# A two-layer graph attention kernel: weight rows through one partition and TensorE, root table early, centring interleaved with the weight products

### Which function is being tuned?

```python
h = maximum(layernorm(x), 0)                    # x: 4096 x 128 f32
H = h @ W_fc + b_fc                             # layer 0
scores = (H @ w_att[:d])[:, None] + (H @ w_att[d:])[None, :] + b_att
x = x + softmax(where(adj > 0, scores, -1e9)) @ H     # adj: 4096 x 4096 int32
h = maximum(layernorm(x), 0)
h = (h @ W).reshape(N, 4, 32)                   # layer 1, four heads
e = leaky_relu(h @ a1 [:, None] + h @ a2 [None, :], 0.2)
o = softmax(where(adj > 0, e, -9e15)) @ h
x = x + gamma * (o - mean(o)) * rsqrt(var(o) + 1e-5) + beta
```

### What does the change do?

The five vectors go by one-row transfers into one partition (`weight_rows`). TensorE multiplies them with a row of ones, which writes them to all partitions of two PSUM banks, and ScalarE copies them from there to where they were loaded before. `W` has a semaphore of its own, and SyncE's wait for six loads now covers `W_fc` and the five vectors. ScalarE runs a one-column root before it waits for the vectors, and makes the first mask before the root of the variances instead of after it. VectorE centres blocks 0 and 1 ahead of the first weight product, blocks 2 and 3 ahead of its sum, and all its blocks ahead of the products for the bias; the products for `W` move behind the scaling of step 6. TensorE waits for `wx0` only before its first projection. (The declarations of semaphores are left out.)

```diff
@@ -105,6 +105,8 @@
         raw0 = part(arena_b, 18432, [NB, 6], f32)
         att_row = part(arena_b, 19200, [2 * D], f32)
         a1_row = part(arena_b, 20224, [2 * DH], f32)
+        ROW_ATT, ROW_FC, ROW_BETA, ROW_A1, ROW_B = 0, 2 * D, 3 * D, 4 * D, 4 * D + 2 * DH
+        weight_rows = part(arena_a, 36864, [640], f32)[0:1, :]
 
         by_att = [part(arena_b, 20480 + n * 1024, [2, D], f32) for n in range(2)]
         by_a1 = part(arena_b, 22528, [2, HEADS, DH], f32)
@@ -186,6 +188,7 @@
         ps_p2 = [ps_p, ps[:, 5 * BANK:5 * BANK + 2 * E1].rearrange("p (k c) -> p k c", k=2)]
         hT2 = [hT[:, :, :], cent[:, :, :]]
         ps_si = [ps[0:HEADS * GB, at:at + P] for at in (6 * BANK + 2 * D, 2 * BANK)]
+        ps_rows = [ps[:, 2 * BANK:2 * BANK + 4 * D], ps[:, 3 * BANK:3 * BANK + 2 * DH + 1]]
         ps_colsum = ps[:, 6 * BANK + P:6 * BANK + P + D]
         ps_acc = ps[:, :].rearrange("p (b c) -> p b c", c=BANK)
 
@@ -526,7 +534,7 @@
                     pool.wait_ge(x1_stored[v], 16 * (s // 2 + 1))
                     pool.dma_start(flat(xb[:, v]), x_v[:, s + 2]).then_inc(xb_in[v], 16)
 
-            pool.wait_ge(beta_in, 16)
+            pool.wait_ge(rows_made, 5)
             for s in range(2):
                 pool.dma_start(flat(xb[:, s]), x_v[:, s]).then_inc(xb_in[s], 16)
             for s in range(NT):
@@ -579,12 +587,10 @@
         @block.scalar
         def _(act):
             act.dma_start(wx0[:, 0:D], w_fc).then_inc(w_in, 16)
-            act.dma_start(wx1[:, 0:D], w1).then_inc(w_in, 16)
-            act.dma_start(att_row, w_att.partition_broadcast(P)).then_inc(w_in, 16)
-            act.dma_start(a1_row, a1.rearrange("n o -> (n o)").partition_broadcast(P)).then_inc(w_in, 16)
-            act.dma_start(bias0[:, 0:D], b_fc.partition_broadcast(P)).then_inc(w_in, 16)
-            act.dma_start(batt[:, :], b_att.partition_broadcast(P)).then_inc(w_in, 16)
-            act.dma_start(bet, beta.partition_broadcast(P)).then_inc(beta_in, 16)
+            for at, n, vector in ((ROW_ATT, 2 * D, w_att), (ROW_FC, D, b_fc), (ROW_BETA, D, beta),
+                                  (ROW_A1, 2 * DH, a1.rearrange("n o -> (n o)")), (ROW_B, 1, b_att)):
+                act.dma_start(weight_rows[:, at:at + n], vector.partition_broadcast(1)).then_inc(w_in, 16)
+            act.dma_start(wx1[:, 0:D], w1).then_inc(w1_in, 16)
 
             act.wait_ge(consts, 5)
 
@@ -604,9 +610,15 @@
                 nc.scalar.activation(mask[0], stage[0], ACT.Sign, bias=neg_half[:, :],
                                      saturate=False).then_inc(masked_act, 1)
 
+            nc.scalar.activation(columns[:, 6:7], eps[:, :], ACT.Sqrt).then_inc(sqrt_table, 1)
+            act.wait_ge(rows_spread, 2)
+            for to, of in ((att_row, ps_rows[0][:, 0:2 * D]), (bias0[:, 0:D], ps_rows[0][:, 2 * D:3 * D]),
+                           (bet, ps_rows[0][:, 3 * D:4 * D]), (a1_row, ps_rows[1][:, 0:2 * DH]),
+                           (batt, ps_rows[1][:, 2 * DH:2 * DH + 1])):
+                nc.scalar.activation(to, of, ACT.Copy).then_inc(rows_made, 1)
+            compare(0)
             act.wait_ge(aggr_made, 7)
             nc.scalar.activation(std[:, :], mv[:, :, 1], ACT.Sqrt, bias=eps[:, :]).then_inc(std0_made, 1)
-            compare(0)
 
             def copy_turned(t, u, free):
                 act.wait_ge(cent_T, t + 1)
@@ -811,30 +823,31 @@
             dve.wait_ge(aggr_made, 7)
             nc.vector.tensor_scalar(neg_mean, mv[:, :, 0], -1.0, None, ALU.mult).then_inc(neg_mean_made, 1)
 
-            dve.wait_ge(w_in, 16 * 6)
-            dve.wait_ge(consts, 5)
-            att = att_row.rearrange("p (k d) -> p k d", k=2)
-            for to, w in zip(by_att, (wx0, bias0)):
-                nc.vector.tensor_tensor(to, w[:, 0:D].unsqueeze(1).to_broadcast([P, 2, D]), att, ALU.mult)\
-                    .then_inc(wx_products, 1)
-            nc.vector.tensor_tensor(
-                by_a1, wx1[:, 0:D].rearrange("p (h d) -> p h d", d=DH).unsqueeze(1).to_broadcast([P, 2, HEADS, DH]),
-                a1_row.rearrange("p (k d) -> p k d", k=2).unsqueeze(2).to_broadcast([P, 2, HEADS, DH]),
-                ALU.mult).then_inc(wx_products, 1)
-            dve.wait_ge(wx_products, 3)
-            nc.vector.tensor_reduce(wx0[:, D:E0], by_att[0], AX, ALU.add)
-            nc.vector.tensor_reduce(bias0[:, D:E0], by_att[1], AX, ALU.add)
-            nc.vector.tensor_reduce(wx1[:, D:E1].rearrange("p (k h) -> p k h", k=2), by_a1, AX, ALU.add)\
-                .then_inc(wx_made, 1)
-            for t in range(NT // 2):
+            def centre(t):
                 for B in (2 * t, 2 * t + 1):
                     last = nc.vector.tensor_scalar(xin[:, B, :], xin[:, B, :], mv[:, B, 0:1], 0.0,
                                                    ALU.subtract, ALU.max)
                 last.then_inc(cent_made, 2)
+
+            centre(0)
+            dve.wait_ge(w_in, 16 * 6)
+            dve.wait_ge(rows_made, 5)
+            att = att_row.rearrange("p (k d) -> p k d", k=2)
+            nc.vector.tensor_tensor(by_att[0], wx0[:, 0:D].unsqueeze(1).to_broadcast([P, 2, D]), att, ALU.mult)\
+                .then_inc(wx_products, 1)
+            centre(1)
+            dve.wait_ge(wx_products, 1)
+            nc.vector.tensor_reduce(wx0[:, D:E0], by_att[0], AX, ALU.add).then_inc(wx_made, 1)
+            for t in range(2, NT // 2):
+                centre(t)
+            nc.vector.tensor_tensor(by_att[1], bias0[:, 0:D].unsqueeze(1).to_broadcast([P, 2, D]), att, ALU.mult)\
+                .then_inc(wx_products, 1)
+            dve.wait_ge(wx_products, 2)
+            nc.vector.tensor_reduce(bias0[:, D:E0], by_att[1], AX, ALU.add).then_inc(bias_made, 1)
             dve.wait_ge(std0_made, 1)
             nc.vector.reciprocal(rstd[:, :], std[:, :]).then_inc(rstd0_made, 1)
             dve.wait_ge(rstd0_made, 1)
-            dve.wait_ge(wx_made, 1)
+            dve.wait_ge(bias_made, 1)
 
             def compare(t, q):
 
@@ -853,8 +866,20 @@
 
 
             first_block = {1: 1, 3: 2, 5: 3}
+            def score_weights():
+                dve.wait_ge(w1_in, 16)
+                nc.vector.tensor_tensor(
+                    by_a1, wx1[:, 0:D].rearrange("p (h d) -> p h d", d=DH).unsqueeze(1).to_broadcast([P, 2, HEADS, DH]),
+                    a1_row.rearrange("p (k d) -> p k d", k=2).unsqueeze(2).to_broadcast([P, 2, HEADS, DH]),
+                    ALU.mult).then_inc(wx_products, 1)
+                dve.wait_ge(wx_products, 3)
+                nc.vector.tensor_reduce(wx1[:, D:E1].rearrange("p (k h) -> p k h", k=2), by_a1, AX, ALU.add)\
+                    .then_inc(wx1_made, 1)
+
             for t in range(NT):
                 scaled(t, t % 2)
+                if t == 6:
+                    score_weights()
                 if t % 2 and t // 2 in first_block:
                     compare(0, first_block[t // 2])
             dve.wait_ge(h0_made, NT)
@@ -1412,11 +1437,16 @@
                     last.then_inc(transposed, 1)
 
 
-            pe.wait_ge(wx_made, 1)
+            pe.wait_ge(w_in, 16 * 6)
+            for to, at, n in ((ps_rows[0], 0, 4 * D), (ps_rows[1], ROW_A1, 2 * DH + 1)):
+                nc.tensor.matmul(to, ones[0:1, :], weight_rows[:, at:at + n], start=True, stop=True)\
+                    .then_inc(rows_spread, 1)
             for t in range(NT + 1):
                 if t < NT:
                     flip(t, t % 2, lambda k: xin[:, 2 * t + k, :], t - 1)
                 if t > 0:
+                    if t == 1:
+                        pe.wait_ge(wx_made, 1)
                     if t > 2:
                         pe.wait_ge(h0_made, t - 2)
                     project(t - 1, (t - 1) % 2, wx0, E0)
@@ -1460,6 +1490,7 @@
                     pe.wait_ge(h1_made, 2 * s)
                 else:
                     pe.wait_ge(h0_made, NT)
+                    pe.wait_ge(wx1_made, 1)
                 project(NT + s, 0, wx1, E1)
 
             def turn_si(g):
```

More of the change, by code:

```diff
@@ L283, in gnn_two_layers @@
         o_x1 = [sem(f"o_x1_{k}") for k in range(2)]
-        beta_in = sem("beta_in")
+        w1_in = sem("w1_in")
+        rows_spread = sem("rows_spread")
+        rows_made = sem("rows_made")
+        sqrt_table = sem("sqrt_table")
+        bias_made = sem("bias_made")
+        wx1_made = sem("wx1_made")
         x1_beta = sem("x1_beta")
```

### Where does the old version spend its time?

One profiled execution on the slowest core, in us unless ns is written; L12 is line 12 of the kernel. 1 busy time (PEld: TensorE's weight loads), 2 busy tenths in 40 slices (PEclk: granted clock), 3 DMA queues, 4 the chain that ended last, 5 costly groups with the idle time before them and its releaser, 6 DMA issues.

```text
span 672.3 us, 22434 instructions
## 1 busy us (share of the span) xinstructions
PE 611.2 (91%) x9998; PEld 531.5 (79%) x9998; DVE 552.7 (82%) x950; ACT 503.4 (75%) x446; POOL 169.1 (25%) x216
## 2 busy tenths in 40 slices
PE   0799999999999995799999999999999999999980
PEld 0775666666666663799999999999999999999970
DVE  4886765654665567998999999999999999999987
ACT  0785554555464558699899999799998899997942
POOL 1000022211322223221432333332324223412220
PEclk9999999999999997899999999999999999999995
DMA  6875699899899710686786884895895877868863
GB/s 220 338 277 208 230 421 385 317 350 365 318 336 344 278 64 24 155 162 132 179 169 157 157 166 122 159 191 127 168 180 129 166 151 170 167 140 175 169 156 105
DMA packets 31711, 138.31 MB, mean 206 GB/s; under 512 B 3840, under 2 KB 8832, under 8 KB 22144
## 3 DMA queue, kind: packets, MB, share of 16 engines
q0 software_dynamic: 15360, 54.53, 41.3%
q1 hardware_dynamic: 15248, 81.93, 32.2%
q10 hardware_dynamic: 1008, 0.43, 0.3%
HBM read 82.28 MB, written 4.26 MB: 129 GB/s over the span
## 4 chain that ended last, share of the span: by engine, by line
PE 59%; DVE 23%; ACT 8%; DMA 4%; issue 4%; SPq 0%; DVEq 0%; ACTq 0%
PE ps L1530 29%; PE ps L1452 23%; DVE arena_a L935 5%; ACT arena_a L698 4%; PE ps L1410 4%; DMA arena_a<-adjT 3%; DVE arena_a L925 2%; DVE arena_b L1132 2%; PE ps L1394 2%; ACT arena_b L698 2%; DMA arena_b<-in_x_dram 2%; DVE arena_b L935 1%; DVE arena_b L1120 1%; DVE cent_hT L1198 1%; DVE arena_a L1120 1%
## 5 line engine op out<-in xcount | busy, mean ns | idle before, releaser
L1530 PE MATMUL ps<-arena_b,arena_a 128*128 128x99 bf16 x6144 | 290.1, 208 | 9.6 <-DVE arena_a L935 4.4
L1530 PEld LDWEIGHTS ps<-arena_b,arena_a 128*128 128x128 fp8e4 x6144 | 279.9, 98 | 13.8 <-issue 5.5
L698 ACT ACTIVATE arena_a<-arena_a,nsj 128x2048 int8<-128x2048 f32 x130 | 249.7, 1992 | 15.2 <-PE ps L1530 15.1
L1452 PE MATMUL ps<-arena_b,adjT 128*128 128x388 bf16 x1024 | 174.4, 327 | 1.5 <-DVE arena_b L898 1.5
L1452 PEld LDWEIGHTS ps<-arena_b,adjT 128*128 128x128 fp8e4 x1024 | 99.0, 97 | 67.8 <-issue 1.8
L596 ACT ACTIVATE adjT<-ps 128x1024 uint16<-128x1024 uint16 x64 | 62.4, 1020 | 92.8 <-PE ps L1410 92.7
L935 DVE TENSOR_TENSOR arena_a<-arena_a,adjT 128x1024 uint32<-128x1024 uint32 x96 | 116.9, 1228 | 12.2 <-ACT arena_a L698 7.3
L543 POOL DMA_DIRECT2D arena_a<-adjT x80 | 78.2, 978 | 136.4 <-PE ps L1530 136.4
L1530 PE MATMUL ps<-arena_b 128*128 128x99 bf16 x2048 | 101.0, 207 | 1.6 <-issue 1.2
L1530 PEld LDWEIGHTS ps<-arena_b 128*128 128x128 fp8e4 x2048 | 94.3, 97 | 2.3 <-issue 1.7
L698 ACT ACTIVATE arena_b<-arena_a,nsj 128x2048 int8<-128x2048 f32 x48 | 92.4, 1991 | 0.0
(11 more groups left out here) (161 smaller groups left out, 477.6 us busy)
## 6 DMA issues: line engine op xcount, KB each, us to landing
arena_a<-in_adj_dram SPq DMA_DIRECT2D x64, 1024.0 KB, 7.3
arena_a<-adjT POOLq DMA_DIRECT2D x80, 512.0 KB, 6.2
arena_a<-si_rows SPq DMA_DIRECT2D x8, 1024.0 KB, 4.5
arena_b<-adjT POOLq DMA_DIRECT2D x16, 512.0 KB, 5.5
arena_b<-in_x_dram SPq DMA_DIRECT2D x4, 512.0 KB, 7.6
arena_b<-in_x_dram POOLq DMA_DIRECT2D x16, 128.0 KB, 6.2
x_rows<-arena_b POOLq DMA_DIRECT2D x16, 128.0 KB, 2.8
arena_a<-x_rows SPq DMA_DIRECT2D x2, 1024.0 KB, 5.8
```

The costliest lines, as they stand in the source:

```text
L698: return nc.scalar.activation(unit_i8[slot(u)][:, :, p], srow[g], ACT.Sign, scale=-1.0, bias=nsj[:, h, 2 * n + p:2 * n + p + 1])
L1452: last = nc.tensor.matmul(ps_l0[s % 2][B % 2], adj_f8[:, J // 2, B * P:(B + 1) * P, J % 2], v0[:, J, :], start=(J == 0), stop=(J == NB - 1))
L1530: return nc.tensor.matmul(ps_acc[:, n // 2, at:at + W1], unit_f8[slot(u)][:, n * P:(n + 1) * P, p], v1[:, group].rearrange("q s c -> q (s ...
```

### How long did it take before?

| | |
|---|---|
| median of 3 runs | 674.35 us |
| the profiled execution's own time | 674.07 us |
| its span | 672.3 us |
| TensorE busy (matrix products) | 611.2 us (91%) |
| VectorE busy | 552.7 us (82%) |
| ScalarE busy | 503.4 us (75%) |
| GpSimd busy | 169.1 us (25%) |
| last weight vector on SyncE's wait list | ends a wait of 9.6 us; first adjacency load issued at 12.61 us |
| weight products on VectorE (L818 to L827) | 16.43 to 18.55 us |
| centring on VectorE (L831, 16 blocks) | 18.55 to 21.76 us |
| root of the variances on ScalarE (L608) | 17.68 us, 0.32 us long |
| centring on ScalarE begins (L621) | 19.81 us |
| first transposition on TensorE (L1388) | 19.16 us |
| first and last scaling into `hx` (L849) | 22.18 and 38.00 us |

### What did the forecast say?

The first 38 us were taken as bound by the chain from x transfers through VectorE's statistics to ScalarE and TensorE, then layer 0 by TensorE. 2.8 + 1.7 = 4.5 us of 674.35 gave 669.8 us, range 666.5 to 673.3 us.

### What happened to the run time?

New time over old: 0.9943, so faster.

The changed kernel takes 670.77 us (median of 4 runs, 670.36 to 671.04), the kernel before, run beside it, 674.75 us (672.95 to 675.8). The ratio is 0.9943 with a 95% interval of 0.9921 to 0.9966, so the change makes the kernel about 4 us faster (2.3 to 5.3 us by the interval). The profiled execution took 670.7 us, its span is 668.9 us.

The account below looks back on a forecast made before the run.

Parts of the forecast that it names:

- The step on transfers: First 38 us: one-partition loads free the transfer engines, so VectorE stops waiting for x; up to 3.49 + 0.17 us, counted 2.8 us.
- The feared case: x still lands at 13.5 us, adjacency sharing the engines; first mask waits until about 18 us; about 677 us.
- The step on ScalarE and VectorE: Before layer 0: table load (1.28 us) and mask (1.99 us) move into ScalarE's waiting, weight products behind centring; together 1.7 us.
- this return: VectorE, step 6 of the projection: the products for W come back there and cost about 0.8 us.
- an earlier start to arrive at the end almost whole: From layer 0 on: TensorE runs without a gap, busy 91% of the span, so the lead should reach the end.
- the first term: Start of the kernel: VectorE no longer waits for x once one-partition loads free the transfer engines; counted 2.8 us.
- the second: Before layer 0: ScalarE's table load and mask moved, VectorE's weight products no longer ahead of centring; together 1.7 us.

### Why the forecast of the time was right, and one of its two terms wrong

**The main cause.** The kernel is faster because five small vectors no longer go to 128 partitions row by row. Those loads held back two things at once: the second half of x, and the semaphore for which SyncE waits before it fetches the adjacency matrix. With the one-row loads, the spreading by TensorE and the copies alone the kernel took 671.21 us, against 670.77 us for the whole change and 674.75 us before. At the start of layer 0's unbroken stretch on TensorE that is a lead of 4.25 us of the whole change's 4.37. With the new order alone it took 674.6 us beside 674.32 us, no gain. The forecast was 669.8 us, 4.5 us less than before; the measured gain is 3.98 us.

**The step on transfers.** The forecast said that the one-row loads would free the transfer engines, so that VectorE would stop waiting for x, and counted 2.8 us for it. That these loads held x up is shown: holding them back until x had landed removed the same gap. The size was low. VectorE's statistics ended with their last combining step at 16.30 us before and at 12.39 us after, 3.91 us earlier: the waits of 3.49 and 0.17 us are gone, and the statistics themselves take 6.32 us in one row instead of 6.61 us in three. How the loads held x up stays open, and it was not by filling the engines: from 8 to 10 us of the kernel before their share was only 0.41 in all, and packets of ScalarE's queue took 8.8% of the engines' time. The low rate that the forecast read, 109 GB/s, is that of this stretch; in the rest of the wait, from 10 to 12 us, it was 221 GB/s. The Trainium skill, "DMA: Bandwidth & Descriptors", section "Queues, rings and completion order", says that each transfer engine takes turns, packet by packet, between the queues that have work for it. From 8 to 10 us the queue of x moved 173 packets and ScalarE's queue 155, which fits such turns but does not show them, and does not settle the low rate.

**What the forecast left out of this term.** It credited only x. The adjacency appeared only as a danger, that an earlier issue would slow x. It was in fact a condition of the gain: its issue moved from 12.61 to 8.21 us, 4.40 us. Holding it back until the statistics were made, with x early as before, gave 674.39 us, ratio 0.9999: nothing left. Letting it go early while the row-by-row loads stayed gave 675.05 us, because x came still later. Both have to move, and the one-row loads move both. The feared case did not come: in the changed kernel the mask starts at 13.06 us, not 18, and once x has begun to land it is not waited for again.

The term also has a part on TensorE that the forecast did not have. With the one-row loads alone, the first scaling into `hx` is only 3.31 us earlier (18.87 against 22.18 us), since two table loads and the copies now stand ahead of ScalarE's centring. The other 0.92 us come in the next four steps: 4.52 us passed from the first scaling to the fifth (23.39 us), where it was 5.44 us before. The reason is in the pace of TensorE. A step's four products took 0.87 us until about 20.4 us and about 0.5 us from there; in the kernel before this turn came only at about 26 us:

```profile
25.05 0.88 PE ps L1394 x4
...
27.62 1.13 DVE L849 SCALAR_TENSOR_TENSOR hx<-ps,rstd,arena_d 128x130 f32<-128x130 f32 x4
```

So fewer steps ran at the slow pace. The rows give the granted clock as 1.00 (2.4 GHz) in all of this time, before and after the turn, so why the products are slow at first is not settled. TensorE had been idle until 19.16 us in the kernel before, and had spread the rows from 8.33 us in the changed one; whether that matters was not tried by itself.

**The step on ScalarE and VectorE.** This step failed. The forecast said that table load and mask would both move into time in which ScalarE waits, and that TensorE could turn block 0 at once; together with the interleaved centring it gave this 1.7 us. In the runs this part moved the start of layer 0 by 0.12 us when added to the one-row loads and by 0.07 us when made alone, both no more than two traces can differ by. It was lost in three places.

First, only the table load and the copies (0.90 us from 10.73 us) found idle time. The mask waits 1.42 us for the adjacency, starts 0.67 us after the statistics have ended, and its 2.00 us still stand ahead of ScalarE's centring, now with the root behind them: the root ends 2.89 us behind the statistics (15.28 less 12.39), where it was 1.70 us before (18.00 less 16.30). So about half of the 1.28 us of table load taken out of this path went into the wait, and the centring begins 0.72 us sooner after the statistics (2.79 us against 3.51). TensorE did turn its first blocks at 13.10 us, but ScalarE copied them only at 15.76 us, and the first product with `W_fc` came at 16.27 us.

Second, against the one-row loads alone the early table still brought the first scaling 1.25 us forward (17.62 against 18.87 us), but only into TensorE's slow time, which ended at about 20.4 us in both kernels. Of the 1.25 us lead, 0.73 us is left at the scalings behind that point (22.66 against 23.39 us).

Third, the products for `W` come back between two scalings: 24.60 to 25.47 us on VectorE, in the chain of waits for 0.76 us. The forecast named this return and its 0.8 us, and that size was right: behind it 0.09 us of the lead is left (27.04 against 27.13 us).

**The table.** Without the early root, and with the copies in front, ScalarE loaded two tables, 1.28 us each, at 10.86 and 13.07 us. The Trainium skill, "ScalarE: Activation LUTs", section "What ACT_TABLE_LOAD costs", gives about 1283 ns for one load, and the trace agrees. The same section adds a drain of about 1380 ns to each switch; the trace does not show it, since the first copy started at 12.15 us, 0.01 us after the load had ended. Its section "Table sets: the hidden batching unit" says that copy is in every set. That is no contradiction to the two loads: the copies were ScalarE's first activations, and the first activation had a load ahead of it in every kernel here; the set loaded for them then did not serve the root. With the one-column root first, one load at 3.46 us served the root, the copies and the mask.

**The sum.** 2.8 + 1.7 = 4.5 us came close to the 4.37 us only by luck: at the start of layer 0 the first term was 1.45 us too low (4.25 us with the one-row loads alone) and the second 1.58 us too high (0.12 us). The forecast also expected an earlier start to arrive at the end almost whole. The lead was 4.37 us at the start of layer 0 and still 4.36 us when layer 1 began (282.28 against 286.64 us in the chain). It was 3.37 us at the last statistics (655.12 against 658.49 us). From the start of layer 1 to there the changed kernel took 372.84 us and the kernel before 371.85 us; six other kernels, which differ from these only in their first microseconds, took 371.53 to 372.91 us. So this part varies by about as much as it took from the lead, and no part of it is put down to the change.

### What carries over to other kernels?

When an early stretch waits for a large load while the rate is low, look at what small loads share its time: a vector that goes to 128 partitions row by row can hold up megabytes. Follow every wait on those small loads, too, since one of them may gate a second large transfer; here both had to come earlier. Before counting a reordering, ask what each moved piece waits for in its new place, and what stands behind it: the mask went ahead of the root only to wait for its data, and what was won ahead of the first product was lost again in slow products and in work moved between two steps.

### What did the runs show of the hardware that was not expected?

- Even with x out of the way, four of the row-by-row loads took 6.06 us from the first issue, and the fifth was in after 6.87 us, at 59 and 34 GB/s and an engine share of 0.20 and 0.12. All five are 0.3 MB or so. They are slow without filling the engines.
- While they and x were under way together, the engine share was 0.41, and x was still late.
- Leaving out the four-byte load to 128 partitions shortened x's gap by only 0.20 us, but ended SyncE's wait 0.59 us earlier (one run).
- TensorE's first steps took 0.87 us for four products that later took about 0.5 us, with a granted clock of 1.00 in the rows of both. The turn came at about 26 us in the kernel before and at about 20.4 us in the changed one.
